# The last closing pair of row blocks as two groups of 256 nodes, and every result stored in two transfers

**Profiler page.** The page is one execution under the profiler, slowest core; times in us unless marked ns, Lnnn a source line. Parts: engine busy times, 40 slices in busy tenths (PEclk is TensorE's granted clock), DMA queues, the critical chain, the costliest instruction groups (busy, mean ns, idle before and its releaser), DMA issues.

```text
span 1008.3 us, 12078 instructions
## 1 busy us (share of the span) xinstructions
PE 937.7 (93%) x4992; PEld 331.6 (33%) x4992; DVE 778.2 (77%) x861; ACT 49.6 (5%) x97; POOL 1.8 (0%) x10
## 2 busy tenths in 40 slices
PE   4669797989999999999999999999999999998994
PEld 1122232323333333333333333333333333344441
DVE  1799999999999897878694874865855896927777
ACT  2100000000000000000000000000000000011111
POOL 0000000000000000000000000000000000000000
PEclk9998899999999999999999999999999999999998
DMA  9999888889898989898899989889799886889941
GB/s 365 410 423 420 337 356 319 350 309 418 334 389 353 406 349 420 361 424 331 366 368 404 404 309 396 345 330 422 277 384 422 317 316 238 336 318 374 420 161 32
DMA packets 57671, 353.25 MB, mean 350 GB/s; under 512 B 14352, under 2 KB 14352, under 8 KB 15376
## 3 DMA queue, kind: packets, MB, share of 16 engines
q1 hardware_dynamic: 49296, 350.38, 86.9%
q10 hardware_dynamic: 8320, 2.10, 0.9%
HBM read 350.36 MB, written 2.10 MB: 350 GB/s over the span
## 4 chain that ended last, share of the span: by engine, by line
PE 69%; DVE 24%; issue 3%; DMA 2%; SPq 1%; ACT 0%; DVEq 0%
PE psum L534 45%; PE psum L543 21%; DVE sums L368 10%; DVE sums L369 8%; DMA adj_slots<-in_u 2%; PE psum L637 1%; DVE sums L366 1%; PE psum L622 1%; PE psum L591 1%; SPq L253 1%; PE psum L557 1%; DMA adj_slots<-in_adj 0%; PE psum L563 0%; DVE sums_folded L376 0%; SPq L240 0%
## 5 line engine op out<-in xcount | busy, mean ns | idle before, releaser
L534 PE MATMUL psum<-adj_slots,feats 128*64 128x512 f32 x2048 | 682.4, 605 | 29.9 <-DMA adj_slots<-in_adj 19.8
L591 PE MATMUL psum<-adj_slots,feats 128*64 128x512 f32 x960 | 420.8, 593 | 0.0
L534 PEld LDWEIGHTS psum<-adj_slots,feats 128*64 128x64 f32 x2048 | 212.5, 140 | 456.9 <-issue 403.4
L368 DVE TENSOR_TENSOR sums<-sums,adj_slots 128x1024 f32<-128x1024 f32 x240 | 293.6, 1224 | 20.8 <-DVE sums L369 0.5
L369 DVE TENSOR_TENSOR sums<-sums,adj_slots 128x1024 f32<-128x1024 f32 x240 | 294.0, 1225 | 8.3
L543 PE MATMUL psum<-adj_slots,feats 128*64 128x512 f32 x1088 | 258.0, 596 | 8.7 <-DVE feats L405 8.7
L543 PEld LDWEIGHTS psum<-adj_slots,feats 128*64 128x64 f32 x1088 | 82.2, 138 | 168.6 <-issue 155.2
L591 PEld LDWEIGHTS psum<-adj_slots,feats 128*64 128x64 f32 x960 | 130.5, 137 | 0.0
L420 DVE TENSOR_TENSOR agg<-psum,agg 128x512 f32<-128x512 f32 (+1 forms) x49 | 33.7, 688 | 99.9 <-PE psum L543 90.3
L298 ACT COPY agg<-psum 128x512 f32<-128x512 f32 x16 | 9.4, 586 | 563.9 <-PE psum L534 437.0
L396 DVE TENSOR_TENSOR work<-psum,feats 128x256 f32<-128x256 f32 x16 | 6.7, 421 | 27.1 <-PE psum L563 27.1
(11 more groups left out here) (47 smaller groups left out, 171.8 us busy)
## 6 DMA issues: line engine op xcount, KB each, us to landing
adj_slots<-in_adj SPq DMA_DIRECT2D x330, 1024.0 KB, 7.8
adj_slots<-in_x SPq DMA_DIRECT2D x4, 512.0 KB, 14.6
adj_slots<-in_u SPq DMA_DIRECT2D x4, 512.0 KB, 15.3
out<-feats ACTq DMA_DIRECT2D x8, 256.0 KB, 4.6
w_par<-in_w SPq DMA_DIRECT2D x6, 16.0 KB, 17.0
bias<-in_b SPq DMA_DIRECT2D x1, 32.0 KB, 13.8
```

Source lines behind the costliest of these rows:

```text
L368: then(nc.vector.tensor_tensor(sums[:, :], sums[:, :], left, ALU.add))
L534: yield nc.tensor.matmul(UP[k % 2][h * D:(h + 1) * D, :], feats[:, v.j * TPB + t, 0:D], blk[:, t, :], start=not seen[h], stop=not todo[h])
L591: done = nc.tensor.matmul(LOW[k % 2], feats[:, v.j * TPB + t, D:2 * D], adj_slots[:, v.slot, t, :], start=not lows, stop=lows == lows_todo ...
```

**Old kernel.**

| what | value |
|---|---|
| median of 3 runs | 1011.78 us (1010.3 to 1012.79) |
| profiled execution: its time | 1010.04 us |
| profiled execution: its span | 1008.3 us |
| TensorE busy | 937.7 us, 93% |
| VectorE busy | 778.2 us, 77% |
| TensorE busy from 970 to 985 us | 15.00 of 15 us, granted clock 1.00 |
| TensorE / VectorE busy from 985 to 1009 us | 8.16 / 17.34 of 24 us, granted clock 0.78 |
| DMA | 353.25 MB, mean 350 GB/s |

**Computes.**

```python
def layer0(x, adj, u):
    keep = (u >= 0.1).astype(x.dtype)
    return jnp.matmul(adj, x * keep / 0.9)

def layer1(X, adj, W, b):
    deg = jnp.clip(jnp.sum(adj, axis=1, keepdims=True) + 1.0, 1.0, None)
    h_neigh = (adj @ X + X) / deg
    out = jax.nn.relu(jnp.concatenate([X, h_neigh], axis=1) @ W + b)
    norm = jnp.linalg.norm(out, axis=1, keepdims=True)
    return out / jnp.maximum(norm, 1e-12)

x = _layernorm(x + layer0(x, adj, L0_gnn_u))
x = _layernorm(x + layer1(x, adj, L1_gnn_W, L1_gnn_b))
```

**Change tried.** The last closing pair (row blocks 0 and 1) becomes two groups: the first handles the nodes 0 to 255 of either row block, the second the nodes 256 to 511. Each has its own turning, columns, adds, product with the weights, `normalise` and `finish`, on half as many elements; there are nine closing groups in place of eight. The adjacency blocks of that pair stay in their slots for both groups and are loaded once. The result of every group is stored in two transfers, one for each row block.

```diff
--- before.py
+++ after.py
...
 Use = namedtuple("Use", "i j slot loads")
+Part = namedtuple("Part", "m c0 c1")
...
@@ -88,7 +89,8 @@
 
 def closing_order():
 
-    return [NB // 2 - 2, NB // 2 - 1] + list(range(NB // 2 - 3, -1, -1))
+    pairs = [NB // 2 - 2, NB // 2 - 1] + list(range(NB // 2 - 3, 0, -1))
+    return [Part(m, 0, TPB) for m in pairs] + [Part(0, 0, TPB // 2), Part(0, TPB // 2, TPB)]
...
+    in_steps = len(groups)
+    groups += [g for part in closing_order() for g in closing_groups(part.m)]
...
-    for group in groups:
+    for at, group in enumerate(groups):
...
         for n, b in enumerate(group):
-            if begin + n == last[b] or b not in kept:
+            if begin + n == last[b] or (b not in kept and at < in_steps):
                 free_at[held.pop(b)] = begin + n + 1
...
+
+        def of_part(a, part):
+
+            return a.rearrange("p (r c) w -> p r c w", r=2)[:, :, part.c0:part.c1]
+
+        def rows(a, part):
+
+            return a[:, 0:2 * (part.c1 - part.c0)].rearrange("p (r c) w -> p r c w", r=2)
...
             def finish(q):
 
+                part = order[q]
+                nt = 2 * (part.c1 - part.c0)
                 act.wait_ge(sq_ready, 2 * q + 1)
-                nc.scalar.activation(stat[:, 1, :], stat[:, 0, :], ACT.Sqrt).then_inc(norm_ready, 1)
+                nc.scalar.activation(stat[:, 1, 0:nt], stat[:, 0, 0:nt], ACT.Sqrt).then_inc(norm_ready, 1)
                 act.wait_ge(centred, q + 1)
-                nc.scalar.activation(rows_squares, rows_work, ACT.Square).then_inc(squared, 1)
+                nc.scalar.activation(rows_squares[:, 0:nt], rows_work[:, 0:nt], ACT.Square).then_inc(squared, 1)
                 act.wait_ge(sq_ready, 2 * q + 2)
-                nc.scalar.activation(stat[:, 5, :], stat[:, 4, :], ACT.Sqrt).then_inc(norm_ready, 1)
+                nc.scalar.activation(stat[:, 5, 0:nt], stat[:, 4, 0:nt], ACT.Sqrt).then_inc(norm_ready, 1)
                 act.wait_ge(result_ready, q + 1)
-                act.dma_start(out[:, order[q] * PT * D:(order[q] + 1) * PT * D].rearrange("p (t d) -> p t d", d=D),
-                              results[q % 2]).then_inc(stored[q % 2], 16)
-
-            for q, m in enumerate(order):
+                home = out[:, part.m * PT * D:(part.m + 1) * PT * D].rearrange("p (t d) -> p t d", d=D)
+                for r in range(2):
+                    act.dma_start(of_part(home, part)[:, r], rows(results[q % 2], part)[:, r]).then_inc(stored[q % 2], 16)
+
+            for q, part in enumerate(order):
+                nodes = slice(part.c0 * P, part.c1 * P)
...
-                nc.scalar.copy(operands[D:2 * D, 0, :], X1T[D:2 * D, :]).then_inc(x1t_out, 1)
-                nc.scalar.copy(operands[0:D, 1, :], X1T[0:D, :]).then_inc(x1t_out, 1)
+                nc.scalar.copy(operands[D:2 * D, 0, nodes], X1T[D:2 * D, nodes]).then_inc(x1t_out, 1)
+                nc.scalar.copy(operands[0:D, 1, nodes], X1T[0:D, nodes]).then_inc(x1t_out, 1)
                 if q >= 1:
                     finish(q - 1)
-            finish(PAIRS - 1)
+            finish(len(order) - 1)
             for q in range(2):
-                act.wait_ge(stored[q], 16 * (PAIRS // 2))
+                act.wait_ge(stored[q], 32 * len(order[q::2]))
...
@@ -441,52 +456,60 @@
             def normalise(q):
 
 
-                m = order[q]
-                tiles = slice(m * PT, (m + 1) * PT)
-                z = psum[:, 2 * (q % 2):2 * (q % 2) + 2, :].rearrange("p r (c w) -> p (r c) w", w=2 * D)
-                own = feats[:, tiles, D:2 * D]
+                part = order[q]
+                nt = 2 * (part.c1 - part.c0)
+                tiles = slice(part.m * PT, (part.m + 1) * PT)
+                z = of_part(psum[:, 2 * (q % 2):2 * (q % 2) + 2, :].rearrange("p r (c w) -> p (r c) w", w=2 * D), part)
+                own = of_part(feats[:, tiles, D:2 * D], part)
+                rdegs = rdeg[:, tiles].rearrange("p (r c) -> p r c", r=2)[:, :, part.c0:part.c1]
+                h, sq = rows(rows_work, part), rows(rows_squares, part)
+                flat, flat_sq = rows_work[:, 0:nt], rows_squares[:, 0:nt]
                 dve.wait_ge(z_done, q + 1)
                 if q >= 1:
                     dve.wait_ge(result_ready, q)
-                then(nc.vector.tensor_tensor(rows_work, z[:, :, 0:D], wide(rdeg[:, tiles], PT), ALU.mult))
-                nc.vector.tensor_tensor(rows_work, z[:, :, D:2 * D], rows_work, ALU.add).then_inc(z_read, 1)
+                then(nc.vector.tensor_tensor(h, z[:, :, :, 0:D],
+                                             rdegs.unsqueeze(3).to_broadcast([P, 2, nt // 2, D]), ALU.mult))
+                nc.vector.tensor_tensor(h, z[:, :, :, D:2 * D], h, ALU.add).then_inc(z_read, 1)
                 dve.wait_ge(z_read, q + 1)
-                then(nc.vector.tensor_tensor(rows_work, rows_work,
-                                             bias[:, :].unsqueeze(1).to_broadcast([P, PT, D]), ALU.add))
...
-                then(nc.vector.scalar_tensor_tensor(out=rows_squares, in0=rows_work, scalar=0.0,
-                                                    in1=rows_work, op0=ALU.max, op1=ALU.mult))
-                then(nc.vector.tensor_reduce(stat[:, 0, :], rows_squares, AX.X, ALU.add))
-
-                nc.vector.tensor_scalar(stat[:, 0, :], stat[:, 0, :], L2_EPS * L2_EPS, None,
+                then(nc.vector.tensor_tensor(flat, flat,
+                                             bias[:, :].unsqueeze(1).to_broadcast([P, nt, D]), ALU.add))
+
+                then(nc.vector.scalar_tensor_tensor(out=flat_sq, in0=flat, scalar=0.0,
+                                                    in1=flat, op0=ALU.max, op1=ALU.mult))
+                then(nc.vector.tensor_reduce(stat[:, 0, 0:nt], flat_sq, AX.X, ALU.add))
...
+                nc.vector.tensor_scalar(stat[:, 0, 0:nt], stat[:, 0, 0:nt], L2_EPS * L2_EPS, None,
                                         ALU.max).then_inc(sq_ready, 1)
                 dve.wait_ge(norm_ready, 2 * q + 1)
-                then(nc.vector.reciprocal(stat[:, 2, :], stat[:, 1, :]))
-                then(nc.vector.scalar_tensor_tensor(out=rows_work, in0=rows_work, scalar=0.0,
-                                                    in1=wide(stat[:, 2, :], PT), op0=ALU.max, op1=ALU.mult))
-                then(nc.vector.tensor_tensor(rows_work, rows_work, own, ALU.add))
-                then(nc.vector.tensor_reduce(stat[:, 3, :], rows_work, AX.X, ALU.add))
-                nc.vector.scalar_tensor_tensor(out=rows_work, in0=wide(stat[:, 3, :], PT), scalar=-1.0 / D,
-                                               in1=rows_work, op0=ALU.mult, op1=ALU.add).then_inc(centred, 1)
+                then(nc.vector.reciprocal(stat[:, 2, 0:nt], stat[:, 1, 0:nt]))
+                then(nc.vector.scalar_tensor_tensor(out=flat, in0=flat, scalar=0.0,
+                                                    in1=wide(stat[:, 2, 0:nt], nt), op0=ALU.max, op1=ALU.mult))
+                then(nc.vector.tensor_tensor(h, h, own, ALU.add))
+                then(nc.vector.tensor_reduce(stat[:, 3, 0:nt], flat, AX.X, ALU.add))
+                nc.vector.scalar_tensor_tensor(out=flat, in0=wide(stat[:, 3, 0:nt], nt), scalar=-1.0 / D,
+                                               in1=flat, op0=ALU.mult, op1=ALU.add).then_inc(centred, 1)
...
             def finish(q):
 
+                part = order[q]
+                nt = 2 * (part.c1 - part.c0)
                 dve.wait_ge(squared, q + 1)
-                then(nc.vector.tensor_reduce(stat[:, 3, :], rows_squares, AX.X, ALU.add))
-                nc.vector.tensor_scalar(stat[:, 4, :], stat[:, 3, :], 1.0 / D, LN_EPS, ALU.mult,
+                then(nc.vector.tensor_reduce(stat[:, 3, 0:nt], rows_squares[:, 0:nt], AX.X, ALU.add))
+                nc.vector.tensor_scalar(stat[:, 4, 0:nt], stat[:, 3, 0:nt], 1.0 / D, LN_EPS, ALU.mult,
                                         ALU.add).then_inc(sq_ready, 1)
                 if q >= 2:
-                    dve.wait_ge(stored[q % 2], 16 * (q // 2))
+                    dve.wait_ge(stored[q % 2], 32 * (q // 2))
                 dve.wait_ge(norm_ready, 2 * q + 2)
-                then(nc.vector.reciprocal(stat[:, 6, :], stat[:, 5, :]))
-                nc.vector.tensor_tensor(results[q % 2], rows_work, wide(stat[:, 6, :], PT),
+                then(nc.vector.reciprocal(stat[:, 6, 0:nt], stat[:, 5, 0:nt]))
+                nc.vector.tensor_tensor(results[q % 2][:, 0:nt], rows_work[:, 0:nt], wide(stat[:, 6, 0:nt], nt),
                                         ALU.mult).then_inc(result_ready, 1)
...
-            for q, m in enumerate(order):
+            for q, part in enumerate(order):
+                m, nodes = part.m, slice(part.c0 * P, part.c1 * P)
...
-                nc.vector.tensor_tensor(operands[0:D, 0, :], COL[g % 2][0:D, :], agg2[0:D, m, :],
+                nc.vector.tensor_tensor(operands[0:D, 0, nodes], COL[g % 2][0:D, nodes], agg2[0:D, m, nodes],
```

(34 more changed lines are left out.)

**After the run.** The kernel needs nearly the same time, 0.15% more.

The change makes the kernel slower by a little: 1012.77 us median of 20 runs (1010.94 to 1014.67) against 1011.59 us for the kernel before in 20 runs beside it (1009.64 to 1012.90). The ratio is 1.0015, 95% interval 1.0009 to 1.0021, which is +1.5 us between +0.9 and +2.1. That is within 0.3%, and clear of noise.

The account below looks back on a forecast made before the run. TensorE sets the pace until 984.35 us, then VectorE is the chain. 2.2 + 1.5 - 0.2 - 2.2 = 1.3 us later, less some 0.5 us at the last store, is net +0.8 us: 1012.6 us, between 1010.3 and 1014.9.

Parts of the forecast that it names:

- no change within 0.3%: Whole kernel: time stays within 0.3% of the kernel before, net +0.8 us; chance 0.88.
- the change acts only on the tail: Last 20.8 us, from TensorE's product end at 984.35 us, and the store behind: only there does the change alter much.
- A start 2.2 us earlier: Before the tail: half the turning and columns precede TensorE's product, so VectorE starts about 2.2 us earlier, nearly all real.
- Thirteen wide operations twice: Last pair on VectorE: each runs twice on half the elements, 0.42 us against 0.69; adds 2.2 us in all.
- six small ones twice: Last pair's statistics, four steps on VectorE, two on ScalarE: 0.2 us whatever their width, coming twice; adds 1.5 us.
- the last square 0.2 us shorter: Last pair on ScalarE: the final square works on half the elements and saves 0.2 us.
- 0.5 us saved by the last store: End of kernel: last store of 128 KB in two transfers, against 256 KB in one, saves some 0.5 us, an estimate.
- The strongest way to slower: Tail: halved TensorE clock makes columns 6.9 us, not 3.4, delaying last adds; end about 1015.2 us; slower overall 0.09.

**Why the prediction was right.**

The forecast was no change within 0.3%, at 1012.6 us; 1012.77 us was measured. That these two agree to 0.2 us is partly luck: the forecast was +0.8 us on 1011.78, the median of three runs, while in 20 runs the kernel before took 1011.59 and the change added 1.2 us by the medians, 1.5 by the ratio. The main cause of the small loss is the fixed cost of the doubled instructions, most of them VectorE's, which outweighs its earlier start. Splitting the last pair lets VectorE begin its last stretch 2.13 us earlier, but doubling its instructions makes that stretch 3.54 us longer (24.35 us in place of 20.81), and the smaller last store gives back 0.47. The sum in the traces is +0.94 us. (All positions below are counted from the end of the product with the weights one pair earlier, since what lies before it differs between executions.)

- **That the change acts only on the tail, where VectorE is the chain.** Right. With eight groups and the doubled stores VectorE read its last whole product at 12.97 us and worked 20.81 us from there, both as in the kernel before, and the time was 1011.39 us against 1011.5. With the two groups and the whole pairs stored in one transfer they were 10.85 and 24.35 us, as in the changed kernel, and the time was 1012.46 us.
- **A start 2.2 us earlier.** Right in size, 2.13 us, and shown to count in full: with the product moved behind the columns of the first half group it came 3.44 us later, and the last result came 3.44 us later (at 38.63 us, in place of 35.19). What limits the gain was seen only in part. The prediction took it from TensorE's shortened work and from the adds. A limit just as near is VectorE itself: before the change it was idle for 2.23 us ahead of the product's first reader. In the changed kernel the work of the pair before ends at 984.08 us and the product at 984.15, so almost no idle time was left to take. With four groups the product ended earlier still, and the start stayed at 2.15 us.
- **Thirteen wide operations twice, 2.2 us more, and six small ones twice, 1.5 us more, the last square 0.2 us shorter.** Right: 3.5 us forecast, 3.54 measured. Half the elements cost 424 ns against 691, and a step on 4 columns 170 ns against 173. The count of groups was tested: with four groups of 128 nodes the stretch grew by 11.04 us and the kernel took 1019.73 us.
- **0.5 us saved by the last store, a quarter of the bytes behind a second issue.** Right in size (0.47). With eight groups and every store in two transfers, nothing was saved behind the last result (3.08 us against 3.07), so it is the half of the bytes that counts, not the two transfers.
- **The strongest way to slower: TensorE's clock is halved behind its new wait, the last two groups of columns take 6.9 us in place of 3.4 and hold back the last adds.** The time shows no such loss, and the traces show why. In the changed kernel's profile TensorE stood still for 2.46 us, the granted clock stayed at 1.00 until 1000 us, the 32 column records took 3.62 us, and the last adds followed VectorE's own work at 999.10 us. With two groups and the whole pairs stored in one transfer, the clock did fall to 0.50 behind the same wait. But it was back at 1.00 from 995 us, the records took 5.31 us and not 6.9, and they ended 0.67 us before VectorE came to the adds. So the fall was rightly feared, and its price was set too high. In the changed kernel's profile the clock fell only at the very end: 0.58 on average from 1000 to 1005 us, when the last product took 1.23 us for 16 records in place of 1.09, beside VectorE's `finish`, where nobody waited for it.

What stays open: +0.94 us in the traces lies at the lower end of the measured interval of +0.9 to +2.1 us. Some 0.2 to 0.6 us (the difference of the medians is 1.2, the ratio gives 1.5) have no place in the traces. Single executions of either kernel differ by over 3 us, and two groups with the whole pairs stored in one transfer measured +1.0 us (ratio 1.0001 to 1.0019), so it may be chance; it wasn't shown.

**What to carry to other kernels.**

Before cutting a last stage in two so that its engine starts earlier, read two numbers. The first is the idle time of that engine ahead of the stage. It bounded what the cut returned here: of 2.23 us two groups took 2.13 and four groups 2.15. The second is its instruction count times what one costs beyond its elements: here each of 13 wide operations paid about 0.17 us more in halves, and each of six small ones about its whole 0.2 us again. Here the engine was the chain from there to the end, nothing hid this cost, and each further cut lost more: 0.94 us with two groups and 8.20 with four, in the traces.

**What was not expected of the hardware.**

- One fall of TensorE's granted clock to 0.50, from about 918.9 to 922.3 us, cost 1.7 us, twice what the change itself costs in the tail. It came behind an idle wait of 2.7 us which the kernel before has too, without a fall in its profile. Of six profiled executions, two had the fall there (that of the changed kernel, where the 32 records behind the wait took 2.85 us, and that of the kernel with the product behind the half group's columns, 3.29 us, in place of 1.97). The wait of 2.46 us in the tail was as fickle: in the changed kernel's profile the clock stayed at 1.00 behind it, and with the whole pairs stored in one transfer it fell to 0.50. Spans of single executions can't be compared for changes of this size; distances from a common moment near the change can, and agreed here to 0.02 us between kernels that share a tail.
- The end of the span follows the bytes of the last store weakly: 3.07 us behind the last result for 256 KB in one transfer, 3.08 for two of 128, 2.60 for two of 64, 2.38 for two of 32. The page "DMA: Bandwidth & Descriptors" of the Trainium skill, in its section "Anatomy of one DMA", gives a transfer issued by GpSimd about 2.0 us that don't depend on its size; these are issued by ScalarE, and the trace has 1.7 us from issue to landing for 64 KB, so the fixed part is smaller here.
